# Two placements inside a pipelined attention and routing step: a ScalarE copy one exponential earlier, a VectorE read one maximum later

**Profiler page.** One profiled execution on the slowest core, in us unless ns is written; L12 is line 12 of the kernel. 1 busy time (PEld: TensorE's weight loads), 2 busy tenths in 40 slices (PEclk: granted clock), 3 DMA queues, 4 the chain that ended last, 5 costly groups with the idle time before them and its releaser, 6 DMA issues. The chain is left out here.

```text
span 1163.7 us, 25357 instructions
## 1 busy us (share of the span) xinstructions
PE 1047.4 (90%) x8340; PEld 780.9 (67%) x8340; DVE 763.3 (66%) x1796; ACT 733.7 (63%) x1500; POOL 567.1 (49%) x675
## 2 busy tenths in 40 slices
PE   4888779899999999999999629999999999999996
PEld 3677534445454445555554419999999999999996
DVE  4777466668777887777774526666666666656663
ACT  3776506556666656666667218777777777777773
POOL 2677512335555555555555543456555454435442
PEclk9999959999999999999999559999999999999999
DMA  5689957788878887888867115999999999999992
GB/s 173 185 260 223 287 137 100 102 110 113 130 110 127 116 123 117 125 116 120 116 142 268 60 42 174 338 334 337 334 335 332 332 332 329 335 319 336 330 336 57
DMA packets 212639, 241.30 MB, mean 207 GB/s; under 512 B 53006, under 2 KB 187613, under 8 KB 212547
## 3 DMA queue, kind: packets, MB, share of 16 engines
q1 hardware_dynamic: 195810, 222.05, 74.5%
q0 software_dynamic: 15552, 17.30, 7.9%
q10 hardware_dynamic: 1188, 0.85, 0.2%
HBM read 197.70 MB, written 41.68 MB: 206 GB/s over the span
## 5 line engine op out<-in xcount | busy, mean ns | idle before, releaser
L1032 ACT ACTIVATE pt<-ps 128x512 f32<-128x512 f32 (+1 forms) x352 | 194.3, 566 | 178.6 <-PE ps L896 177.2
L1307 POOL DMA_INDIRECT out_rows<-yg,tab x64 | 145.4, 2271 | 221.6 <-DMA out_rows<-yg,tab 194.8
L1341 PE MATMUL ps<-xgT,w_sb 128*128 128x128 f32 x2048 | 240.9, 276 | 0.0
L1341 PEld LDWEIGHTS ps<-xgT,w_sb 128*128 128x128 f32 x2048 | 235.3, 193 | 0.2
L1098 DVE CUSTOM_DVE_ANT_0 masked_scores<-ps,tri 128x384 bf16<-128x384 f32 (+1 forms) x256 | 153.5, 620 | 58.3 <-PE ps L851 57.7
L1425 DVE TENSOR_TENSOR w_lo<-w_sb,w_hi 128x2048 fp32r<-128x2048 f32 x64 | 146.7, 2292 | 60.0 <-ACT w_hi L1390 60.0
L1390 ACT CAST w_hi<-w_sb 128x2048 fp32r<-128x2048 f32 x64 | 121.5, 1898 | 88.1 <-PE ps L1358 87.9
L851 PE MATMUL ps<-qk 96*128 96x384 bf16 (+3 forms) x512 | 144.4, 315 | 22.7 <-DVE negm L1098 10.1
L768 POOL TENSOR_SCALAR_AFFINE_SELECT pt<-pt 128x512 f32<-128x512 f32 x128 | 82.9, 648 | 154.0 <-ACT pt L1032 153.9
L1395 ACT ACTIVATE hT<-ps,b1T 128x128 f32<-128x128 f32 x512 | 146.4, 369 | 11.7 <-PE ps L1341 6.6
L1356 PE MATMUL ps<-w_hi,h_hi 128*128 128x256 f32 x512 | 151.3, 296 | 0.0
(11 more groups left out here) (157 smaller groups left out, 1789.6 us busy)
## 6 DMA issues: line engine op xcount, KB each, us to landing
w_sb<-in_L_ffn_w SPq DMA_DIRECT2D x128, 1024.0 KB, 7.7
qk_parts<-parts SPq DMA_DIRECT2D x96, 192.0 KB, 4.3
qk<-qk_parts SPq DMA_DIRECT2D x32, 576.0 KB, 6.3
qk<-qk_parts SPq DMA_DIRECT2D x96, 128.0 KB, 6.9
qk<-qk_parts SPq DMA_DIRECT2D x96, 64.0 KB, 7.2
x_sb<-in_x SPq DMA_DIRECT2D x8, 512.0 KB, 5.2
v_rows<-va SPq DMA_DIRECT2D x8, 512.0 KB, 4.6
vs<-v_rows SPq DMA_DIRECT2D x32, 128.0 KB, 8.0
```

The source lines that it names most:

```text
L1032: act.activation(dst, src, ACT.Exp).then_inc(b_exp, 1)
L1307: pool.indirect_dma_start(out=out, out_offset=bass.IndirectOffsetOnAxis(ap=tab[:, a.s - 1, 0:1].bitcast(U32), axis=0), in_=yg[:, a.u], in_ ...
L1341: mm = pe.matmul(ps[:, 2 + 2 * (a.u % 2) + n // 4, (n % 4) * P:(n % 4 + 1) * P], w1_sb[:, a.u, c, n * P:(n + 1) * P], xgT[:, a.u % 2, c, : ...
```

**Starting point.**

- median of 3 runs: 1172.06 us (1169.14 to 1196.17)
- profiled execution: 1165.46 us, span 1163.7 us
- TensorE busy over the span: 1047.4 us (90%)
- VectorE busy: 763.3 us (66%)
- ScalarE busy: 733.7 us (63%)
- GpSimd busy: 567.1 us (49%)
- stretch 240 to 600 us (attention): TensorE / VectorE / ScalarE / GpSimd busy: 342.36 / 286.07 / 221.10 / 185.40 us of 360
- the same stretch: granted clock, DMA share: 1.00, 0.82

**Task.**

```python
x = x + xattn(layernorm(x), ctx)    # 8 x 512 tokens, 256 channels, 16 heads of 16; causal + cross attention
x = x + ffn(layernorm(x))           # 64 experts, top 3, capacity 128
# inside ffn:
logits = xf @ gate_w + gate_b
top_l, top_i = top_k(logits, 3)
gates = softmax(top_l)
oh = one_hot(top_i.reshape(-1), E)
pos = (cumsum(oh, axis=0) * oh).sum(-1) - 1      # place of a token in its expert's buffer
```

**Patch.**

`copy_normal(r[1])` moves from behind ScalarE's exponential k = 8 to behind k = 7, so ahead of the ninth exponential. On VectorE, `pick` stays behind the maximum k = 2, and the drain and `place_rows` (a reduction over the picked places, the scaled gates, a drain, the slots) move behind the maximum k = 3. No operation is added or removed.

```diff
@@ ScalarE step
                     if k == 5 and r[1].exists:
                         normalise(r[1])
-                    if k == 8 and r[1].exists:
+                    if k == 7 and r[1].exists:
                         copy_normal(r[1])
@@ VectorE step
                     if k == 2 and r[2].exists:
                         pick(r[2])
+                    if k == 3 and r[2].exists:
                         dve.drain()
                         place_rows(r[2])
```

**Predicted.** The prediction took TensorE to bound the attention step; 9.7 us from the copy and 6.2 us from the places made 16 us at most, less 1 to 2 us, so 1172 us would become 1157.5 us, range 1151 to 1168.

**Outcome.** Run time went down by 1.6%.

| | before | after |
|---|---|---|
| median, same comparison | 1172.34 us | 1152.47 us (1151.58 to 1153.89) |
| ratio, 95% interval | | 0.9841 [0.9816, 0.9865] |
| one full step of the attention stage | 15.03 us | 14.38 us |
| TensorE busy from 240 to 600 us | 342.36 of 360 us | 357.60 of 360 us |

The ratio compares fast executions alone: one of the four before, at 1196.17 us, counts as slow and is left out, so the ratio is not the quotient of the two medians. It is a gain of 1172.34 x 0.0159 = 18.6 us, with an interval of 15.8 to 21.6 us. The two profiled executions, single ones, differ by less, 1163.7 - 1149.8 = 13.9 us in their spans. In them the stage from the first transposed maxima (L874) to the start of the last copy (L1059) took 511.9 us before and 496.6 us after, 15.3 us less.

A forecast was written before the change was run, and what follows sets the result against it.

The forecast's parts named there:

- the 2% that was thought out of reach: Whole kernel: faster by over 2% needs more than 23 us, above all of TensorE's visible idle time of 17 us.
- TensorE bounds the step: Attention stage: TensorE busy 342 of 360 us at granted clock 1.00; VectorE and ScalarE leave 2.5 us or more per step.
- The copy, sized at 0.37 us a step: Copy of normal rows runs about 0.65 us earlier, so the gate logits' 0.37 us wait goes; 26 steps, 9.7 us.
- The ninth exponential starts 0.15 us later: ScalarE, behind the moved copy: the ninth exponential starts some 0.15 us later, which its readers can bear.
- The places, sized at 0.27 us a step: VectorE, before the fourth maximum: some 0.27 of the sixth score tile's 0.36 us wait goes; 23 steps, 6.2 us.
- The fifth and sixth maxima come 0.5 us later, and slack absorbs it: VectorE: both maxima come about 0.5 us later; their banks are wanted only behind the projection and output transposes.
- One to two us off for waits that move elsewhere: Attention stage: 1 to 2 us taken off the 16 us sum for waits that move elsewhere.

**Why the prediction was right in direction and range, and where its terms were off.**

The main cause of the gain is that two waits of TensorE, which bounds the attention step, are gone. The full step fell from 15.03 to 14.38 us; with the copy's move alone it fell to 14.60 us, with the places' move alone to 14.82 us, so the two parts add: 0.43 + 0.21 = 0.64 us of the 0.65 us. 23 full steps of 0.65 us are 15.0 us of the 15.3 us by which the attention stage shortened in the profiled executions. The timed gain was 18.6 us with an interval of 15.8 to 21.6 us, or 1.6%, under the 2% that was thought out of reach. The other 3 us have no cause in the traces: the two profiled executions differ by only 13.9 us, as the part ahead of the stage was 2.1 us longer in the changed kernel; what follows the stage took 489.1 us before and 488.4 us after, and between 486.4 and 494.8 us over the five kernels profiled, without an order that follows the edits. The kernel before itself had medians of 1172.34 and 1166.84 us in two comparisons, so its level moves by more than these 3 us. The measured 1152.47 us lies 5.0 us under the forecast of 1157.5 us and 1.5 us inside the range of 1151 to 1168 us; that it still fell inside is in part luck.

- *TensorE bounds the step.* Right. Its busy time in 240 to 600 us rose from 342.4 to 357.6 us, at a granted clock of 1.00 in both; what was left idle fell from 17.6 to 2.4 us.
- *The copy, sized at 0.37 us a step, the wait that the trace showed for the gate logits.* Right in mechanism, a little small: the copy alone took 0.43 us off the step, and 10.6 us off the stage where 9.7 were forecast. The wait is counted from the modelled end of the matmul before it, and the logits can start a little ahead of that end: they now follow the start of the tenth score tile by key by 0.32 us, where they followed it by 0.76 us. The fall of this distance of two starts, 0.44 us, is the gain, and not the wait.
- *The ninth exponential starts 0.15 us later.* Wrong, without effect. With the copy moved alone it started 4.96 us after the transposed maxima of the step, as before: its scores arrive only then, and the copy fits ahead of them. The exponential started 0.27 us behind the start of the copy, although the copy's record lasts 0.37 us.
- *The places, sized at 0.27 us a step.* Right in mechanism, too large: with the places moved alone the step fell by 0.21 us, and the stage by 3.5 us where 6.2 were forecast; of the missing 2.7 us the size of the step's gain is 1.4 us (23 x 0.06), and up to 0.9 us can be one early step, which waited 1.3 us for the DMA of the maxima where it waited 0.4 us before. The fourth maximum and the sixth score tile by query did start 0.30 us earlier. But the sixth score tile by key behind it started only 0.22 us earlier, as it now waits for the fourth exponential: in one step of the changed kernel that ends at 402.47 us and the tile starts at 402.52. In 240 to 600 us the profile names an exponential as what released the weight load of a score tile by key 10 times in the changed kernel, and 25 times with the places behind the fifth maximum, against once before. The remaining 0.08 us went to this next limit.
- *The fifth and sixth maxima come 0.5 us later, and slack absorbs it.* The delay was mis-sized and the conclusion held. The fifth started 0.81 us later in its step and the sixth 0.80 us, and the fifth's last read ended at 403.80 us, 0.16 us before the score tile that reuses its bank started at 403.96. With the places behind the fifth maximum instead of the fourth, the fifth maximum came 1.11 us earlier than in the change, and the step stayed at 14.38 us.
- *One to two us off for waits that move elsewhere.* Not needed on the sum. The copy gave 0.06 us a step more than its term and the places 0.06 us less, so the two terms, 0.37 + 0.27 = 0.64 us, met the measured 0.65 us; that these two errors cancel is luck. The deduction is the main reason why 14.5 us were forecast where the stage gave 15.3.

**What to carry to other kernels.**

Where one engine is near full in a pipelined step, look for its few true idle gaps and ask which operation of another engine's list stands ahead of the one that it waits for; moving that operation by one place can be free, as here, if the operation that it now precedes, or follows, has slack. Size such a move by the distance from start to start in the timeline and by the next wait that would end last, not by the idle time alone. Waits at different places of one in-order list can add up, and a run with each move alone shows whether they do.

**What the runs showed of the hardware that was not expected.**

VectorE's slot operation, 128x3 elements, took 0.16 us in the kernel before and 0.44 us in the changed kernel. In one step of the changed kernel it started at 402.88 us, inside GpSimd's mask of 402.63 to 403.30 us, and ended at 403.32, with that mask. Before, it ran at 404.88 us and the mask of its step started only later, at 405.65:

```profile
404.88 0.16 DVE L1191 SCALAR_TENSOR_TENSOR slot<-place,top_i 128x3 uint32<-128x3 f32 x1
...
405.65 0.65 POOL L768 TENSOR_SCALAR_AFFINE_SELECT pt<-pt 128x512 f32<-128x512 f32 x1 [2.53 <-ACT pt L1032]
```

With the places behind the fifth maximum instead of the fourth it started at 401.82 us, behind the mask's end at 401.72, and took 0.16 us again. Over the whole changed kernel, 22 of the 32 slot operations took 0.44 or 0.45 us, each of them ending within 0.02 us of the end of a mask that it had started in; the other ten took 0.16 or 0.17 us, and only one of these started in a mask, 0.06 us ahead of its end. So the slot operation was held for 0.28 us until GpSimd's operation was over, and that is most of the 0.31 us by which the delay of the fifth maximum exceeded the 0.5 us that were forecast. The Trainium skill, page "SBUF — State Buffer", section "SBUF: two separate sides", says that VectorE and GpSimd share a pair of ports as an exclusive lock, held for the whole instruction, and that a VectorE operation with two SBUF inputs meets it when GpSimd reads SBUF. By that rule, the traces agree: the slot operation reads `place` and `top_i` from SBUF, and it is long in the two kernels where it starts inside the mask (medians of 0.44 us with both moves and with the places alone) and short in the three where it does not (0.16 us).
